# The moments of retention's first norm, placed one slot later in a decoder layer's pipeline

### What does this kernel compute?

```python
scores = jnp.einsum('bhsd,bhtd->bhst', Q, K) / math.sqrt(DH)
mask = _decay_mask(S)                      # 0.99 ** (i - j) at and below the diagonal, else 0
retained = jnp.einsum('bhst,bhtd->bhsd', scores * mask, V)
mu = jnp.mean(retained, axis=-1, keepdims=True)
var = jnp.var(retained, axis=-1, keepdims=True)
normed = (retained - mu) * jax.lax.rsqrt(var + LN_EPS) * gamma + beta   # the first norm
G = jax.nn.sigmoid(x @ Wg + bg)
return normed * G @ Wo + bo
...
x = _layernorm(x + retention(x))           # the second norm
```

### What was edited?

VectorE takes the moments of a group's first norm one slot later: not at the end of step 3, in which the group's last sums come out, but in step 0 behind that step's decayed weights. GpSimd's scale and shift from these moments stay in step 0, but behind the subtraction of that step and no longer ahead of it. ScalarE's normalisation moves from the end of step 0 to the head of step 1. The arithmetic is the same.

```diff
     def act_slot(s):
         g, k = s // GT, s % GT
+        if k == 1 and begun(g - 4) and kind(g - 4) == "ret":
+            act_normalise(0, g - 4, O[g % 2]).then_inc(f_On.of(g - 4), 1)
         if k == 0 and begun(g - 1) and kind(g - 1) == "ret":
             act_values(g - 1)
...
-        if k == 0 and begun(g - 4) and kind(g - 4) == "ret":
-            act_normalise(0, g - 4, O[g % 2]).then_inc(f_On.of(g - 4), 1)
...
     def pool_slot(s):
...
+        if 0 <= s - LT < TILES:
+            pool_low(s - LT)
         if k == 0 and begun(g - 4) and kind(g - 4) == "ret":
             pool_rescale(0, g - 4)
-        if 0 <= s - LT < TILES:
-            pool_low(s - LT)
...
     def dve_slot(s):
...
         if 0 <= s - LT < NG * GT:
             dve_decayed(s - LT)
+        if k == 0 and begun(g - 4) and kind(g - 4) == "ret":
+            dve.wait_ge(*f_O(2 * (g - 4) + 1))
+            dve_scalars(0, g - 4, O[g % 2])
         if k == 0 and begun(g - 1) and kind(g - 1) == "ret":
             dve_values(g - 1)
...
-        if k == 3 and begun(g - 3) and kind(g - 3) == "ret":
-            dve.wait_ge(*f_O(2 * (g - 3) + 1))
-            dve_scalars(0, g - 3, O[(g - 3) % 2])
```

### What did one profiled run look like?

One profiled execution on the slowest core, in us unless ns is written; L12 is line 12 of the kernel. 1 busy time (PEld: TensorE's weight loads), 2 busy tenths in 40 slices (PEclk: granted clock), 3 DMA queues, 4 the chain that ended last, 5 costly groups with the idle time before them and its releaser, 6 DMA issues.

```text
span 1197.0 us, 49004 instructions
## 1 busy us (share of the span) xinstructions
PE 1014.7 (85%) x19213; PEld 773.3 (65%) x19213; DVE 838.2 (70%) x2356; ACT 699.1 (58%) x1629; POOL 858.3 (72%) x830
## 2 busy tenths in 40 slices
PE   5888888789999999998999998877777899999552
PEld 3555555556666666666666666776766799999331
DVE  7776776788988887777878777544443466676585
ACT  3555555576666655555555554445454577777377
POOL 3777777777777667788887778656567556677596
PEclk8988787899999998889999997588899899999786
DMA  4675332323333333332333332212222245441463
GB/s 137 170 207 161 90 89 84 90 72 106 113 105 102 113 109 102 114 108 85 105 110 88 93 96 73 61 52 68 63 59 68 75 120 147 141 134 55 145 189 93
DMA packets 153184, 125.45 MB, mean 105 GB/s; under 512 B 22123, under 2 KB 141420, under 8 KB 152924
## 3 DMA queue, kind: packets, MB, share of 16 engines
q1 hardware_dynamic: 131996, 92.36, 27.5%
q0 software_dynamic: 8416, 17.38, 4.4%
q10 hardware_dynamic: 12544, 12.59, 3.5%
HBM read 45.64 MB, written 30.95 MB: 64 GB/s over the span
## 4 chain that ended last, share of the span: by engine, by line
PE 43%; POOL 21%; issue 15%; ACT 9%; DVE 8%; another core or an unknown queue 1%; DMA 1%; ACTq 1%; POOLq 0%; SPq 0%; DVEq 0%
PE bank L1333 10%; PE bank L1324 10%; POOL Plo L870 8%; POOL block_rows L887 3%; PE bank L691 3%; POOL rstd L879 3%; DVE st L975 2%; PE bank L557 2%; PE bank L606 2%; PE bank L624 2%; PE bank L708 2%; ACT O L828 1%; ACT G L1348 1%; PE bank L1316 1%
## 5 line engine op out<-in xcount | busy, mean ns | idle before, releaser
L870 POOL TENSOR_TENSOR Plo<-P 128x1024 f16<-128x1024 f32 x192 | 363.3, 1895 | 126.2 <-ACT P L822 82.1
L1377 POOL DMA_INDIRECT expert_rows<-yo,ix x135 | 170.8, 1266 | 103.4 <-DVE ix L1371 63.6
L1348 ACT ACTIVATE G<-bank,we 128x128 f32<-128x128 f32 x540 | 154.1, 370 | 80.8 <-PE bank L1324 54.2
L920 DVE TENSOR_REDUCE mx<-bank 128x16 f16<-128x1024 f32 x128 | 156.7, 1224 | 35.4 <-PE bank L533 33.3
L1333 PE MATMUL bank<-we,G 128*128 128x128 f32 x1080 | 152.8, 287 | 26.6 <-issue 13.3
L578 PEld LDWEIGHTS bank<-Vh,P 64*128 64x128 bf16 x3072 | 123.7, 94 | 61.6 <-issue 37.4
L887 POOL DMA_INDIRECT block_rows<-xs,slots x128 | 130.5, 1020 | 39.9 <-issue 33.0
L1324 PE MATMUL bank<-hTb,we 128*128 128x128 f32 x1080 | 152.0, 286 | 8.2 <-ACT hTb L1340 5.4
L1333 PEld LDWEIGHTS bank<-we,G 128*128 128x128 f32 x1080 | 138.2, 200 | 30.8 <-issue 15.4
L578 PE MATMUL bank<-Vh,P 64*128 64x17 f16 (+1 forms) x3072 | 144.5, 170 | 9.5 <-ACT O L966 6.0
L1324 PEld LDWEIGHTS bank<-hTb,we 128*128 128x128 f32 x1080 | 138.9, 201 | 11.5 <-ACT hTb L1340 6.8
(11 more groups left out here) (201 smaller groups left out, 2078.7 us busy)
## 6 DMA issues: line engine op xcount, KB each, us to landing
Kst<-kh SPq DMA_DIRECT2D x192, 64.0 KB
Qz<-qh SPq DMA_DIRECT2D x192, 64.0 KB
xrow<-block_rows SPq DMA_DIRECT2D x135, 65.0 KB
y_t<-expert_rows SPq DMA_DIRECT2D x16, 512.0 KB, 4.1
Kst<-kl SPq DMA_DIRECT2D x96, 64.0 KB
Qz<-ql SPq DMA_DIRECT2D x96, 64.0 KB
xs<-x SPq DMA_DIRECT2D x16, 256.0 KB
cT<-ctxt SPq DMA_DIRECT2D x16, 256.0 KB
```

The lines of the kernel that those rows point to most:

```text
L870: pool.tensor_tensor(Plo[n % 3][:, :], P32[n % 3][:, :], upper(n), ALU.subtract).then_inc(f_Pl.of(n), 1)
L920: dve.tensor_reduce(columns, bank[:, S_BANK:S_BANK + 2, :].rearrange("p r (j i k) -> p r j i k", i=2, k=S), AX_X, ALU.max, negate=True).th ...
L1348: i = act.activation(G[b][:, c, :], bank[:, 2 + p, c * P:(c + 1) * P], ACT.Gelu_apprx_tanh, bias=we[b][:, B1 + c:B1 + c + 1])
L1377: pool.indirect_dma_start(ydst[:, :], bass.IndirectOffsetOnAxis(ix2[s % DEEP][:, :], 0), yo[s % DEEP][:, :], None).then_inc(b_sc.of(s), 16)
```

### How fast was the old version?

| | us |
|---|---|
| time, median of 3 runs | 1198.11 (1195.91 to 1202.26) |
| the profiled execution's own time | 1198.29 |
| its span in the profile | 1197.0 |
| TensorE matmul busy (share of the span) | 1014.7 (85%) |
| GpSimd busy | 858.3 (72%) |
| VectorE busy | 838.2 (70%) |
| ScalarE busy | 699.1 (58%) |
| GpSimd's subtraction L870, 192 times | 363.3 busy, 1895 ns each |

### What did the forecast say?

No engine is full in retention; a ring of waits bounds it. Its turn grows from 14.18 to 16.15 us, 2.0 more, over 13 groups 26 us, taken as 24: 1222 us, range 1204 to 1238, chance of slower 0.74.

### Did it help?

Slower: a run takes 3.4% more time than it did.

The changed kernel takes 1241.65 us (median of 10 runs, 1236.09 to 1257.98) beside 1201.08 us of the kernel before (10 runs, 1193.11 to 1206.88). The ratio, taken without the one slow run of 1257.98 us, is 1.0343, 95% interval 1.0307 to 1.038: slower by 3.4%. The profiled execution took 1240.0 us, its span is 1238.7 us, 41.7 us more than before.

The account below looks back on a forecast made before the run.

Parts of the forecast that it names:

- the ring: Retention's chain of waits, closing once per group from gate matmul through norm to Wo product; turn forecast 14.18 to 16.15 us.
- VectorE's idling ahead of the moments: VectorE in retention: the change takes away this wait, 29.8 us in 13 groups, yet the kernel was predicted slower.
- ScalarE's move: ScalarE in retention: its order was claimed to stay as it was, norm, then queries, then copies.
- the 6.33 us: New ring's first term: Wo product's start to the end of step 0's scores, 167.75 - 161.42.
- 14.18: One turn before the change, from one Wo product to the next, 175.60 - 161.42, in us.
- 13 groups: Count in retention by which the 2.0 us lost per turn was multiplied, giving 26 us.
- the last few groups of retention: End of retention: no gate matmul there, so they may lose less; the 26 us was lowered to 24.

### Why was the prediction right in its direction and too small in its size?

The prediction said slower, 1222 us, range 1204 to 1238. The kernel took 1241.65, above the range: 40.6 us more than before, where 24 were forecast.

**Main cause of the outcome.** Before, GpSimd's scale and shift for the first norm waited only for the sums and their moments. After, they wait for a longer path: the scores of step 0, VectorE's decayed weights, and GpSimd's own subtraction of 1.89 us. ScalarE's norm, the queries behind it, VectorE's gating and TensorE's Wo product all follow, and the next scores come behind that product in TensorE's order. In one turn scale and shift now start 3.28 us after the decayed weights do, where they started 0.25 us after. So the delay closes on itself and is paid in each group: a turn of the ring, from one group's gate to the next, went from 14.48 to 17.05 us, and TensorE's wait for the normed tiles from 5.1 to 34.2 us over 11 turns. Each move alone shows it: GpSimd's subtraction put ahead of scale and shift, with nothing else changed, took 1249.44 us beside 1209.65; the moments behind the decayed weights, with GpSimd's order as before, took 1237.48 beside the same 1209.65.

**What held.** That taking away VectorE's idling ahead of the moments would not pay: it vanished (29.8 us in the trace of before), came back as a wait of 2.86 us a turn for scores, and the kernel got slower. That ScalarE's move changes nothing: the order of its instructions is the same in both traces, since nothing of retention stands between the end of step 0 and the head of step 1. And the ring that the prediction drew, which one such delay lengthens in every group, is the one that the chain of the changed kernel shows. Its terms, forecast and measured in one turn:

| term | forecast, us | measured, us |
|---|---|---|
| Wo product's start to the end of step 0's scores | 6.33 | 6.99 |
| from there to the subtraction's start (decayed weights) | 1.19 | 1.35 |
| subtraction to scale and shift | 1.88 | 1.98 |
| scale and shift to the norm's start | 1.85 | 1.85 |
| norm to the next Wo product | 4.90 | 4.90 |
| sum | 16.15 | 17.07 |

**First step that failed: the 6.33 us, a term read from one turn.** The prediction took "from the Wo product's start to the end of step 0's scores" from a turn in which the gate's matmul took 1.25 us; in the changed kernel it took 1.83 to 1.90 in each of the 11 turns. This term is 0.66 us of the missing 0.92; the other 0.26 are the hand-overs between engines, which the sum by durations left out. The change made little of the 0.66: in the 11 turns of the kernel before, the gate's matmul took between 1.13 and 2.07 us and this stretch between 4.95 and 7.44, on average 6.76, against 7.01 in the changed kernel. The turn read was a fast one, and others stood in the same trace:

```profile
164.24 1.25 PE L606 MATMUL bank<-xT,W 128*128 128x512 f32 x2
...
192.43 2.07 PE L606 MATMUL bank<-cT,W 128*128 128x512 f32 x2
```

The granted clock was 0.86 in the turn that was read and 0.80 in the next one of the same trace, as in the changed kernel's turn. The turn that was read as before, 14.18, was itself 0.30 shorter than the mean of 14.48. So a turn lost 17.05 - 14.48 = 2.57 us, not 2.0.

The Trainium skill says of this clock, in "TensorE: Matmul & The Clock Gate", section "What's actually happening": "the default state is throttled, and activity releases the throttle". Two pairs of rows agree: the clock fell from 0.84 to 0.80 over the 11 turns as TensorE waited more, and was 0.87 when matmuls whose results are overwritten filled that wait. The length of the wait does not set the clock alone here: with only the moments moved, TensorE waited 26.1 us for the normed tiles, less than the 34.2 of the whole change, and the clock was lower, 0.77. And the filled kernel's turns were 16.84 us against 17.05, so the time hardly followed.

**Second step that failed: the count.** The prediction multiplied by 13 groups, the number of idle waits that vanished, but the norm comes in 16. The prediction also held that "the last few groups of retention have no gate matmul and may lose less". They lost more: 11.9 us in the stretch with the last four norms, about 3.0 each, where the 11 turns before lost 28.3, 2.57 each. Between the first and the fifth gate it was 6.9 us, 5.4 of them after the fourth gate, where the first of the norms comes. The gate's matmul was taken for a part that closes the ring; but in the last groups, too, the changed kernel's chain runs through the decayed weights and the subtraction to scale and shift (from 248.54 to 251.82 us, and again from 265.93 to 269.20). What else closes the ring there was not tested by itself. Each of the two steps alone would have left the time inside the range: 16 losses of 1.97 us make 31.5 us, 13 of 2.57 make 33.4, and 16 of 2.57 make 41.1.

**Third: the range.** Its upper end of 1238 us stands 37 us above the 1201.08 measured for before, and the stretches with retention's norms lost 28.3 + 11.9 + 6.9 = 47.1 us in the profiled execution, in which 6.8 us fewer in the experts and 1.4 more elsewhere leave 41.7. With turns between 13.14 and 15.83 us, from gate to gate, already visible before, a range taken from one turn was too narrow. That 41.1 comes so near the measured 40.6 is in part luck, as the first and the last norms lost more than 2.57 us and the experts' scatter took some of it back.

### What carries over to other kernels?

An idle wait ahead of an instruction may be the cheap end of a ring: before moving it, write down what the result will hang on in its new place, in the order of each engine's queue, and follow it until it comes back to itself. Put what is long and needed late behind what is short and needed soon: one subtraction of 1.89 us in each group, put ahead of four small operations, cost about 40 us here. A cost per turn is read as the mean of many turns, and multiplied by every group that goes through the ring.

### What did the runs show of the hardware that was not expected?

The same gate matmul took 1.13 us at the higher level of TensorE's clock (2.4 GHz) and 2.07 at the lower (1.2 GHz) within one execution, from one turn to the next. Filling a wait of 3.1 us with matmuls in every turn raised the granted clock from 0.80 to 0.87, but in the profiled execution the slow matmuls then fell elsewhere in the turn: lengths alternated between 16.2 and 17.9 us, and the mean stayed at 17.05 from the eighth gate to the last. A higher mean clock is therefore no sign by itself that the path got shorter.

The changed kernel and the one with only GpSimd's subtraction put ahead both settled on turns of 17.06 to 17.07 us, though there the gate matmul takes 1.90 us in the one and 1.12 in the other. No run shows why they meet.
